# Query rotary sums on GpSimd, half of the normalisation on ScalarE, packed weights, an earlier weight load

**Trace summary.** The page is one execution under the profiler, slowest core; times in us unless marked ns, Lnnn a source line. Parts: engine busy times, 40 slices in busy tenths (PEclk is TensorE's granted clock), DMA queues, the critical chain, the costliest instruction groups (busy, mean ns, idle before and its releaser), DMA issues.

```text
span 1518.2 us, 36239 instructions; the slowest of 8 cores (1501.6 to 1518.2 us)
## 1 busy us (share of the span) xinstructions
PE 1403.9 (92%) x11205; PEld 781.5 (51%) x11296; DVE 1228.9 (81%) x1555; ACT 1063.6 (70%) x1716; POOL 151.8 (10%) x316
## 2 busy tenths in 40 slices
PE   4388899999999999999999999889899999999996
PEld 3365354655665656556565565544344444444443
DVE  5868577888999999999999999239888988888851
ACT  3342344887888888888888887687778787878710
POOL 2030000000100011000000000003220000000011
PEclk9699999999999999999999999999999999999998
DMA  8594102324424244240111101327776666666674
GB/s 206 161 218 80 27 2 39 58 41 85 92 54 85 41 89 89 54 85 13 40 27 26 40 3 17 112 73 221 220 230 197 191 187 194 193 185 191 188 215 141
DMA packets 86022, 167.32 MB, mean 110 GB/s; under 512 B 28192, under 2 KB 34496, under 8 KB 85248
## 3 DMA queue, kind: packets, MB, share of 16 engines
q1 hardware_dynamic: 65344, 104.03, 23.7%
q0 software_dynamic: 20496, 60.96, 18.6%
HBM read 154.30 MB, written 35.65 MB: 125 GB/s over the span
## 4 chain that ended last, share of the span: by engine, by line
PE 78%; DVE 8%; DMA 6%; issue 5%; ACT 1%; POOL 0%; DVEq 0%; SPq 0%; ACTq 0%; POOLq 0%
PE ps L1012 16%; PE ps L927 16%; PE ps L1074 13%; PE ps L1030 12%; PE ps L974 8%; PE ps L998 3%; DMA xts<-xt 2%; PE ps L954 2%; PE ps L945 2%; PE ps L1059 2%; DMA csk_sb<-csk 2%; DVE mx L1308 2%; DMA wkr_sb<-wkr 1%; PE ps L888 1%; PE ps L1015 1%
## 5 line engine op out<-in xcount | busy, mean ns | idle before, releaser
L1308 DVE TENSOR_REDUCE mx<-ps 128x1 f32<-128x1024 f32 (+3 forms) x640 | 641.3, 1056 | 62.3 <-PE ps L932 34.5
L1142 ACT ACTIVATE et<-ps 128x512 bf16<-128x512 f32 x1088 | 582.4, 602 | 136.5 <-PE ps L974 68.9
L1012 PE MATMUL ps<-qh,ka 115*128 115x512 bf16 (+3 forms) x1280 | 388.3, 348 | 5.6 <-ACT et L1142 2.5
L927 PE MATMUL ps<-ka,qh 112*128 112x512 bf16 (+1 forms) x1152 | 330.5, 366 | 2.4 <-DVE mx L1308 1.4
L974 PEld LDWEIGHTS ps<-va,et 128*128 128x128 bf16 x4352 | 215.8, 97 | 101.1 <-issue 27.5
L974 PE MATMUL ps<-va,et 128*128 128x65 bf16 x4352 | 247.7, 194 | 9.5 <-DVE ytok L1345 5.3
L1030 PE MATMUL ps<-xnTq,w1c 128*128 128x512 bf16 x1000 | 240.7, 381 | 6.8 <-DMA w1c<-w1bf 5.0
L1012 PEld LDWEIGHTS ps<-qh,ka 115*128 115x128 bf16 x1280 | 119.1, 97 | 97.2 <-issue 25.8
L1030 PEld LDWEIGHTS ps<-xnTq,w1c 128*128 128x128 bf16 x1024 | 100.1, 98 | 126.1 <-issue 7.4
L1178 ACT ACTIVATE t<-ps,b1t 128x512 f32<-128x512 f32 x128 | 86.6, 680 | 95.8 <-PE ps L1030 95.8
L1204 ACT ACTIVATE g<-t,biases 128x1024 f32<-128x1024 f32 x128 | 145.4, 1137 | 1.6 <-DVE hq L1379 1.4
(11 more groups left out here) (108 smaller groups left out, 1314.3 us busy)
## 6 DMA issues: line engine op xcount, KB each, us to landing
w1c<-w1bf SPq DMA_DIRECT2D x128, 256.0 KB, 3.7
w2c<-w2bf SPq DMA_DIRECT2D x128, 256.0 KB, 3.3
xtile<-xb SPq DMA_DIRECT2D x32, 512.0 KB, 6.0
w1bf<-w POOLq DMA_DIRECT2D x8, 1024.0 KB, 10.4
w2bf<-w POOLq DMA_DIRECT2D x8, 1024.0 KB, 8.7
xts<-xt POOLq DMA_DIRECT2D x32, 256.0 KB, 5.2
rsd<-os POOLq DMA_DIRECT2D x32, 256.0 KB, 3.8
rl<-rsd POOLq DMA_DIRECT2D x32, 256.0 KB, 4.5
```

The costliest lines, as they stand in the source:

```text
L927: ins = e.matmul(bank[:, m:m + wd], QH[0:112, hd % 3, oi * 128:(oi + 1) * 128], KA[0:112, hd % 4, at + m:at + m + wd], start=True, stop=no ...
L1012: ins = e.matmul(bank[:, at:at + w], KA[0:115, h % 4, kt * 128:(kt + 1) * 128], QH[0:115, h % 3, q0:q0 + w], start=True, stop=not own)
L1142: e.activation(weights(U)[:, 0:w], bank[:, 0:w], AF.Exp, scale=SCALE96).then_inc(s_ex, 1)
L1308: e.reduce_max(MX[:, oi, at:at + 1], slot(n)[:, 0:w], axis=AX.X).then_inc(s_mx, 1)
```

**Timings so far.**

| | us |
|---|---|
| median of 2 timed runs | 1518.74 (1518.16 to 1519.33) |
| profiled execution | 1519.76 |
| its span on core 0, the slowest | 1518.2 |
| spans of the 8 cores | 1501.6 to 1518.2 |
| TensorE busy | 1403.9 (92%) |
| VectorE busy | 1228.9 (81%) |
| ScalarE busy | 1063.6 (70%) |
| GpSimd busy | 151.8 (10%) |

**Reference program.**

```python
xn = _layernorm(x)                                   # x: (4, 4096, 1024)
q_c = shape_heads(xn @ Wq, 64)
q_r = _rope(shape_heads(xn @ Wqr, 32))               # x1*cos - x2*sin, x2*cos + x1*sin
latent = xn @ Wkvd
k_c, v = shape_heads(latent @ Wku, 64), shape_heads(latent @ Wvu, 64)
k_r = _rope(xn @ Wkr)                                # shared by the heads
scores = einsum('bhqd,bhkd->bhqk', [q_c, q_r], [k_c, k_r]) / sqrt(96)   # causal
e = exp(scores - max(scores))
attn = e / (sum(e) + exp(lobo_log))
y = (attn @ v) @ Wo
h = fix(pwl_gelu(fix(xn @ w1 + b1)))                 # fix: multiples of 2^-8
out = x + y + fix(h @ w2 + b2)
```

**Patch.** The six weight matrices of the first stage are laid out on the host so that each of the 128 partitions reads one stretch of memory, and WQ is held in four pieces. Odd tiles are normalised by ScalarE, as scale·x + bias, from two coefficients that VectorE computes; even tiles stay on VectorE. Of the queries' rotation VectorE does the four products and GpSimd the two sums, with semaphores both ways, since there is one set of product buffers. The loads of Wku, Wvu and the constants move from the third to the fifth key slab in GpSimd's program, those of three of the four WQ pieces from behind the fifth to behind the seventh. In the passage to the feed-forward part, SyncE issues the first six tiles of w1 and Wo one head sooner, and `heads_out` and `second` come two hidden tiles later. The orders of the first stage are built anew, with the new costs.

```diff
 # projection_orders: model of the first stage
-            hold = {"kvd": 0.0, "wqr": 0.0, "rest": read.get(("kr", 3, 0))}.get(name, 0.0)
+            hold = {"kvd": 0.0, "wqr": 0.0, "rest": read.get(("kr", 5, 0))}.get(name, 0.0)
...
+        if t < len(stats) and t % 2 == 0:
+            offer("dve", known(std.get(t), end.get(("tr", t - 5)) if t >= 5 else 0.0), 0, "scale", t)
+        elif t < len(stats):
+            offer("act", known(coef.get(t), end.get(("tr", t - 5)) if t >= 5 else 0.0), 0, "scale", t)
+        t = 2 * len(coef) + 1
         if t < len(stats):
-            offer("dve", known(std.get(t), end.get(("tr", t - 5)) if t >= 5 else 0.0), 0, "scale", t)
+            offer("dve", std.get(t), 0, "coef", t)
...
 # SyncE
-            if h == H - 1:
+            if h == H - 2:
                 e.wait_ge(s_wf, 288)
                 e.wait_ge(s_kev, len(COPIED))
                 for fc in range(6):
...
 # GpSimd
-            e.dma_start(out=dst[:, 0:n, :], in_=src.rearrange("(k p) c -> p k c", p=128)
+            e.dma_start(out=dst[:, 0:n, :].rearrange("p k c -> p (k c)"), in_=src
                         ).then_inc(landed, 16)
...
+        def rope_sums(b, g):
+            done = ROPED.index((b, g))
+            c = slice(b * 512, (b + 1) * 512)
+            e.wait_ge(s_rh, done + 1)
+            e.tensor_tensor(QR[:, 0, g, c], RT[:, 0, :], RT[:, 1, :], ALU.subtract
+                            ).then_inc(s_ra, 1)
+            e.wait_ge(s_pd, read_by_dve("qa", b, g))
+            e.tensor_tensor(QR[:, 1, g, c], RT[:, 2, :], RT[:, 3, :], ALU.add
+                            ).then_inc(s_ra, 1)
...
         for what, i in DVE_FIRST:
+            if what == "read" and PSTEPS[i][0] == "qa":
+                rope_sums(*PSTEPS[i][1:])
...
-            if what == "read" and PSTEPS[i] == ("kr", 5, 0):
-                e.wait_ge(s_pd, read_by_dve("kr", 5, 0))
+            if what == "read" and PSTEPS[i] == ("kr", 7, 0):
+                e.wait_ge(s_pd, read_by_dve("kr", 7, 0))
                 for piece in range(1, 4):
                     load_wq(piece)
-            if what == "read" and PSTEPS[i] == ("kr", 3, 0):
+            if what == "read" and PSTEPS[i] == ("kr", 5, 0):
                 load_w(wku, wkud, 2, s_wkt)
...
 # TensorE, feed-forward part
-        for n in range(4, 164):
+        for n in range(4, 166):
             if n < 128:
                 hidden(n // 32, n % 32)
-            if 4 <= n < 36:
-                heads_out(n - 4)
-            elif n >= 36:
-                second((n - 36) // 32, (n - 36) % 32)
+            if 6 <= n < 38:
+                heads_out(n - 6)
+            elif n >= 38:
+                second((n - 38) // 32, (n - 38) % 32)
...
 # ScalarE
+        def scale(t):
+            e.wait_ge(s_cf, t // 2 + 1)
+            if t >= 5:
+                e.wait_ge(s_pmm, step("tr", t - 5))
+            e.activation(xnt[:, t % 5, :], xtile[:, t % 5, :], AF.Identity,
+                         bias=mv[:, t % 5, 4:5], scale=mv[:, t % 5, 3:4]).then_inc(s_lno, 1)
...
 # VectorE
+        def ln_coef(t):
+            e.wait_ge(s_std, t + 1)
+            m = mv[:, t % 5, :]
+            after(e.reciprocal(m[:, 3:4], m[:, 2:3]))
+            e.scalar_tensor_tensor(m[:, 4:5], m[:, 0:1], -1.0, m[:, 3:4], ALU.mult, ALU.mult
+                                   ).then_inc(s_cf, 1)
...
+            done = ROPED.index((b, g))
+            if done >= 1:
+                e.wait_ge(s_ra, 2 * done - 1)
             e.tensor_tensor(RT[:, 0, :], lo, c, ALU.mult)
-            e.tensor_tensor(RT[:, 1, :], hi, s_, ALU.mult)
+            e.tensor_tensor(RT[:, 1, :], hi, s_, ALU.mult).then_inc(s_rh, 1)
+            if done >= 1:
+                e.wait_ge(s_ra, 2 * done)
             e.tensor_tensor(RT[:, 2, :], hi, c, ALU.mult)
-            after(e.tensor_tensor(RT[:, 3, :], lo, s_, ALU.mult))
-            e.tensor_tensor(QR[:, 0, g, b * 512:(b + 1) * 512], RT[:, 0, :], RT[:, 1, :],
-                            ALU.subtract)
-            e.tensor_tensor(QR[:, 1, g, b * 512:(b + 1) * 512], RT[:, 2, :], RT[:, 3, :],
-                            ALU.add).then_inc(s_pd, 1)
+            e.tensor_tensor(RT[:, 3, :], lo, s_, ALU.mult).then_inc(s_pd, 1)
...
 # host
+    def packed(a, pieces=1):
+        a = np.asarray(a, dtype=np.float32)
+        k, c = a.shape[0] // 128, a.shape[1] // pieces
+        return f32(a.reshape(k, 128, pieces, c).transpose(2, 1, 0, 3).reshape(pieces * 128, k * c))
```

More of the change, by code:

```diff
@@ L70, in projection_orders @@
     loaded = turn = done_slab = done_block = 0
-    x, w, stats, std, scale, at, end, read = {}, {}, {}, {}, {}, {}, {}, {}
+    x, w, stats, std, coef, scale, at, end, read = {}, {}, {}, {}, {}, {}, {}, {}, {}
     def known(*times):
@@ L145, in projection_orders @@
         elif engine == "dve":
-            took = {"stats": 1.6, "scale": 1.05}.get(what[0]) or (2.3 if what[1][0] == "kr" else 4.4)
+            took = {"stats": 1.6, "scale": 1.05, "coef": 0.4}.get(what[0]) or (2.3 if what[1][0] == "kr" else 3.0)
             free[engine] = now + took
@@ L153, in projection_orders @@
                 dve.append(what)
+            elif what[0] == "coef":
+                coef[what[1]] = now + took
+                dve.append(what)
             else:
@@ L159, in projection_orders @@
         elif engine == "act":
-            took = 0.3 if what[0] == "std" else 1.1 if what[1][0] == "tr" else 0.66
+            took = (0.3 if what[0] == "std" else 1.25 if what[0] == "scale"
+                    else 1.1 if what[1][0] == "tr" else 0.66)
             free[engine] = now + took
@@ L163, in projection_orders @@
                 std[what[1]] = now + took
+                act.append(what)
+            elif what[0] == "scale":
+                scale[what[1]] = now + took
                 act.append(what)
@@ L449, in build_program @@
     xbd, xtd = din("xb", [T, E]), din("xt", [E, 2048])
-    wqd, wqrd, wkrd = din("wq", [E, E]), din("wqr", [E, 512]), din("wkr", [E, 64])
-    wkvdd, wkud, wvud = din("wkvd", [E, 256]), din("wku", [256, E]), din("wvu", [256, E])
+    wqd, wqrd, wkrd = din("wq", [512, 2048]), din("wqr", [128, 4096]), din("wkr", [128, 512])
+    wkvdd, wkud, wvud = din("wkvd", [128, 2048]), din("wku", [128, 2048]), din("wvu", [128, 2048])
     wod, w1d, w2d = din("wo", [E, E]), din("w1", [FF, E]), din("w2", [FF, E])
@@ L471, in build_program @@
     s_tabk = [sem(f"tabk{i}") for i in range(3)]
-    s_ln, s_vh, s_pmm, s_pa, s_pd = sem("ln"), sem("vh"), sem("pmm"), sem("pa"), sem("pd")
+    s_vh, s_pmm, s_pa, s_pd = sem("vh"), sem("pmm"), sem("pa"), sem("pd")
     s_var, s_std, s_wqrt, s_wkt = sem("var"), sem("std"), sem("wqrt"), sem("wkt")
@@ L480, in build_program @@
     s_idb = sem("idb")
+    s_cf, s_lne, s_lno = sem("coef"), sem("ln_even"), sem("ln_odd")
+    s_rh, s_ra = sem("rope_half"), sem("rope_sum")
     s_neg, s_ph = sem("neg"), sem("ph")
@@ L516, in build_program @@
             st = sb(p, "bnst", [128, 2, 2, 6], F32)
-            mv = sb(p, "bnmv", [128, 5, 4], F32)
+            mv = sb(p, "bnmv", [128, 5, 5], F32)
             SLAB = sb(p, "slab", [128, 3, 8, 256], BF16)
@@ L524, in build_program @@
             RT = sb(p, "ropetmp", [128, 4, 512], F32)
-            WQ = sb(p, "wq_sb", [128, 8, 1024], BF16)
+            WQ = sb(p, "wq_sb", [128, 4, 8, 256], BF16)
         with ExitStack() as a:
@@ L559, in build_program @@
     BY_DVE = [i for what, i in DVE_FIRST if what == "read"]
+    ROPED = [PSTEPS[i][1:] for i in BY_DVE if PSTEPS[i][0] == "qa"]
     def step(*q):
@@ L608, in stage_end, with scaled @@
         e.wait_ge(s_bar, 5 * stage)
+    def scaled(e, t):
+        e.wait_ge((s_lne, s_lno)[t % 2], t // 2 + 1)
     def copied(kind, pair, part):
@@ L621, in sp_program @@
             if t >= 5:
-                e.wait_ge(s_ln, t - 4)
+                scaled(e, t - 5)
             load_x(t)
@@ L739, in load_wq @@
         def load_wq(i):
-            e.dma_start(out=WQ[:, :, 256 * i:256 * i + 256],
-                        in_=wqd[:, 256 * i:256 * i + 256].rearrange("(k p) c -> p k c", p=128)
-                        ).then_inc(s_wqt[i], 16)
+            e.dma_start(out=WQ[:, i, :, :].rearrange("p k c -> p (k c)"),
+                        in_=wqd[128 * i:128 * i + 128, :]).then_inc(s_wqt[i], 16)
         load_csk(3)
         load_csk(4)
-        e.wait_ge(s_ln, 19)
+        scaled(e, 18)
         load_wq(0)
@@ L769, in pool_program @@
                     e.dma_start(out=dst, in_=src).then_inc(s_cst, 16)
+        e.wait_ge(s_ra, 2 * len(ROPED))
         e.wait_ge(s_wkt, 48)
@@ L874, in pe_program @@
             if kind == "tr":
-                e.wait_ge(s_ln, s + 1)
+                scaled(e, s)
                 for k in range(8):
@@ L893, in pe_program @@
                     if kind == "q":
-                        wt = WQ[:, dc, part * 128:(part + 1) * 128]
+                        wt = WQ[:, part // 2, dc, (part % 2) * 128:(part % 2) * 128 + 128]
                     else:
```

(23 more changed lines are left out.)

**Outcome.** New time over old: 1.3497, so slower.

The changed kernel takes 2057.03 us (median of 11 runs, 2038.58 to 2179.39) against 1518.7 us before. In some runs of either kernel the cores of one die ran slower at a lower granted clock, so the ratio, 1.3497 with a 95% interval of 1.346 to 1.3535, and the ratios further down compare the undisturbed runs alone. The changed kernel is slower by 35%, on every core alike: spans from 2009.9 to 2037.0 us in the profiled run.

The account below looks back on a forecast made before the run. TensorE, busy almost without a break, was taken as the path, with the projections held by VectorE and transfers. Projections 31 us gross, 16 to 17 counted, plus passage about 5, gave about 22: 1519 - 22 = 1497 us, range 1484 to 1510.

Parts of the forecast that it names:

- the two extra hidden tiles ahead of the output projection: Passage to the feed-forward part: with the earlier load, removes about 5 us of TensorE's waits of 5.0 and 2.9 us.
- the earlier weight load: Passage: first feed-forward weights, awaited 5.0 us by TensorE, load sooner; about 5 us together with two more hidden tiles ahead.
- the rest: Whole change: projections 16 to 17 us and passage about 5, together about 22 us saved.
- The first stage: Projections, first 168 us: 31 us gross, 16 to 17 counted after ScalarE and TensorE order and GpSimd's pace hide some.
- The removals: Projections, VectorE: 16 normalisations replaced by tiny coefficients, 6 us; GpSimd takes waiting and sums, 12 us at most.
- its wait of 8.5 us for the rotary table: Projections, 25.84 us stretch from 83.03 us: later weights moved behind two more key slabs regain 8 of VectorE's 11.7 idle us.
- The key-rotary weights: Projections' start, 21.04 us transfer from 3.17 us with small packets: packed weights bring it forward by perhaps 5 us.
- ScalarE's share of the normalisation: Projections: VectorE loses 16 normalisations of 0.82 us, gains 16 coefficients; an estimated 0.4 us saved each, 6 us.
- GpSimd's two sums: Query rotation: GpSimd takes 1.56 us of waiting and sums, eight times; 12 us at most, if it keeps pace.
- The passage: Into the feed-forward part: earlier load and two more hidden tiles ahead remove about 5 us of TensorE's waits.
- the wait of 2.9 us for the transposed heads: Passage: one of two TensorE waits, beside 5.0 us for first feed-forward weights; about 5 us to be removed.
- The rival that the forecast named: Projections and attention: late query weights, slow GpSimd sums add 30 us of waits; 1530 us or more; over 2% slower 0.03.

**Why the prediction was wrong.**

The forecast was 1497 us, 22 us less than before, with a range of 1484 to 1510; measured were 2057.03 us, 35% more.

- **The step that failed: the two extra hidden tiles ahead of the output projection were counted as pure gain.** The forecast took about 5 us off the passage into the feed-forward part for them and for the earlier weight load, and looked no further: the lasting shift of the order had no term in its sum. But the same loop carries the distance to the second products through all 128 tiles. SyncE issues the tiles of w1 (for the hidden tiles) and w2 (for the second products) in turn from one queue; the issue of w1 tile n stands behind a w2 load that waits for second product n - 39. At the old distance of 36 tiles that product is done two pairs of tiles (a pair is one hidden tile and one second product, 3.45 us) before w1 tile n is needed, 6.9 us; at 38 it ends just before. Each w1 transfer then lies bare: TensorE waited for w1 90 times, 3.8 us each, 343.2 us, all but one of them this way. This is the main cause: the shift alone, put into the old kernel, took 2070.99 us with 357.1 us of such waits; the changed kernel without it took 1506.21 us; and with the shift kept and w2 merely issued two places later in the queue it took 1501.73 us. The rows for it were in the trace before: w1 and w2 issued 0.4 us apart, every 3.45 us, and the queue's waits for the second product, 122 of them.

- **The second half of the loss is the clock.** Waiting at every pair, TensorE was granted 0.73 of its clock on average over 800 us, a mix of its two levels of 1.2 and 2.4 GHz; half of the first-layer matmuls took 586 ns or more, where the median before was 379. Two stretches show both levels, the first behind 3.94 us of idle, the second behind 3.3 us of products (busy times of PE, PEld, DVE, ACT, POOL, then clock, DMA share, GB/s):

```profile
1309.00:1312.40 3.40, 3.40 (x9) 1.17 (x10) 0.00 (x0) 0.00 (x0) 0.00 (x0) 0.50 0.23 69
...
1322.00:1323.60 1.60, 1.60 (x8) 0.54 (x6) 0.21 (x1) 0.68 (x1) 0.00 (x0) 1.00 0.00 0
```

  Against the changed kernel without the shift, the longer matmuls add 187.2 us to the 343.2 us of waits. The low clock follows the waits, for the same order without them ran at 1.00. The Trainium skill, "TensorE: Matmul & The Clock Gate", section "HAM oscillation — how this bites in real kernels", tells of a loop that waits for a transfer at each tile and so starts each tile at the low clock; this trace agrees in the main: after the 3.94 us of idle before 1308.95 us the clock stood at 0.50, and eight first-layer matmuls took 3.57 us where eight took 1.73 us at 1107.30 us. Not every tile began low: at 1327.08 us four matmuls took 1.02 us, and only the next ones slowed. With a shift of one tile, where only 38 tiles waited, the first-layer matmuls took 386 ns on average, in place of 520.

- **That the rest would save time was right: 13.9 to 18.3 us where 22 were forecast** (1506.21 us without the shift, 1501.73 us with the shift and the later w2 issue, against 1520.07 us for the kernel before beside them).

- **The first stage was mis-sized: 16 to 17 us forecast, 8.4 us measured**, as the mean start of attention (166.3 to 157.9 us). The removals came as forecast: VectorE's busy time in the first 168 us of core 0 fell from 123.70 to 106.84 us, though the last 10 us of them are attention already in the changed kernel, and its wait of 8.5 us for the rotary table is gone. The key-rotary weights land 15.6 us after their issue in place of 21.0. But TensorE's first latent product on core 0, which had waited 2.35 us for them until 24.45 us, now starts at 24.67 us, held by tiles and ScalarE's work, so these 5 us bought nothing there. TensorE now waits for ScalarE's share of the normalisation, and the last part of the stage hangs on TensorE and GpSimd. Two views of the changed kernel's first 175 us show it; the waits (us, times, longest) and the chain (start us, us, what):

```profile
PE ps L911 <- ACT xnt L1133: 18.7, 9, 3.9
...
PE ps L911 <- DVE xnt L1292: 17.8, 5, 10.1
```

```profile
140.44 5.36 PE ps L922 x48
145.96 8.60 PE ps L932 x39
155.46 0.69 DVE ropetmp L1329
156.28 1.10 POOL qr L777
157.51 1.27 POOL qr L780
159.68 3.57 PE ps L979 x8
```

  L911 are the transposes, L922 and L932 the projections, L979 the first matmul of attention, and L777 and L780 GpSimd's sums. From 140 to 154.6 us TensorE works almost without a break, and what VectorE saved is no longer on the path; GpSimd's two sums, 1.27 us each where VectorE had 0.69 and 0.68, stand at the very end, and TensorE's first matmul of attention comes after 5.1 us of idle. No run took the parts of this stage apart, so how much each of them gave stays open.

- **The passage: about 5 us forecast; the earlier load brought it, and the two tiles did not.** The wait of 5.0 us for the first w1 tile is gone without the shift too, so the early load does it. Without the shift the wait of 2.9 us for the transposed heads stays. With it that wait is gone, but the seventh hidden tile now comes ahead of the output projection, and its w1 tile, the first beyond the six buffers, is issued by SyncE only when the transposed heads (L720) have landed. TensorE waits 4.8 us for it, in the changed kernel:

```profile
987.17 1.34 SPq L720 DMA_TRANSPOSE qc<-ytok  x1
991.25 7.45 SPq L682 DMA_DIRECT2D w1c<-w1bf  x7
...
994.73 3.57 PE L1065 MATMUL ps<-xnTq,w1c 128*128 128x512 bf16 x8 [4.83 <-DMA w1c<-w1bf]
```

  So the two tiles cost 1.9 us of waits at the very place where they were to save some. The kernel with the shift and the later w2 issue was still 4.5 us faster than the one without the shift; behind 960 us its TensorE waited 9.2 us in place of 11.2. Whether the rest comes from the shift was not shown.

- **The rival that the forecast named did not come.** It feared late query weights and slow GpSimd sums. In the changed trace TensorE's products with those weights never wait for their transfer, and GpSimd waits 41.1 us for VectorE's products, while no wait of VectorE for the sums shows. The forecast looked for the slow side where the work was moved, and not where only an order was moved.

**What to carry to other kernels.**

When one queue issues two streams of loads in turn, each load inherits the waits of all loads ahead of it. Before moving the consumer of one stream, write down for a load of the other what its issue waits for through the queue, and how much work lies between that and its use. Here two pairs of tiles (6.9 us) covered the transfers, one pair (3.45 us) cost 48 us in all, and none cost some 530 us. A shift in a loop is not a change at the loop's start: it holds for every turn, and the lag of the issues has to be shifted with it.

**What the runs showed of the hardware that was not expected.**

A landing of 3 us that lies bare cost more than itself: 3.8 us of idle at each pair of tiles brought a clock of 0.73 with it, and 187.2 us more of matmul time, over half as much again as the waits. With a shift of one tile, 38 waits of 1.2 us, the clock from 1130 to 1430 us stayed at 0.98, and the same three groups of matmuls took 480.0 us where they took 475.0 without a wait: the waits themselves lengthen the matmuls little.

The transfers had not become slower. The changed kernel's w1 tiles land in a median of 3.2 us, before in 3.7: the profile shows a wait for a DMA though the DMA engines are busy only 0.22 of the time, because a transfer of the usual length is issued too late. The Trainium skill, "DMA: Bandwidth & Descriptors", section "Anatomy of one DMA — SWDGE (gpsimd) path", says that any wait for a semaphore takes place on the issuing sequencer before the transfer is dispatched. This trace agrees, on SyncE's queue: its own waits for the second product (L688) come to 836.2 us in 122 waits, against 291.1 us in as many before.
